# Graph network layer with residual LayerNorm: one more pass takes its x_i from TensorE, picks are made three tails ahead, and four rings change size

## The edit

Pass 16 joins the passes whose x_i comes from TensorE, so that 16 of the 416 gathers are left out and four more expansions are made. VectorE makes the picks of a tail three steps ahead of it and not one, and the ring of picks grows from two tails to four. The ring of dense x goes from five buffers to four, that of node rows and spread lists from four to three, and these are loaded two steps ahead of their use in place of four.

```diff
-    FROM_NODES = [i in (0, 1, 2, 3, 5, 7, 9, 11, 13, 15) for i in range(ITERS)]
+    FROM_NODES = [i in (0, 1, 2, 3, 5, 7, 9, 11, 13, 15, 16) for i in range(ITERS)]
...
-    RING_H, RING_X, RING_B = 15, 5, 3
+    RING_H, RING_X, RING_B = 15, 4, 3
...
-    RING_Z, RING_S, RING_Y, RING_O, RING_E, RING_G, RING_N, RING_P = 3, 2, 7, 2, 2, 3, 4, 4
+    RING_Z, RING_S, RING_Y, RING_O, RING_E, RING_G, RING_N, RING_P = 3, 2, 7, 4, 2, 3, 3, 4
...
                 for s in range(AHEAD - 2, LAST + 5):
-                    while subs < len(SUBS) and SUB_AT[subs] <= s + 4:
+                    while subs < len(SUBS) and SUB_AT[subs] <= s + 2:
                         load_sub(subs)
...
             def dve_step(s):
                 b = TAIL_OF.get(s)
-                ahead = TAIL_OF.get(s + 1)
+                ahead = TAIL_OF.get(s + 3)
```

## The computation

```python
x_j = x[j_idx]
x_i = x[i_idx]
msg = jnp.concatenate([x_i, x_j - x_i], axis=-1)
h = jax.nn.relu(msg @ W1 + b1)      # 64 -> 64
h = jax.nn.relu(h @ W2 + b2)        # 64 -> 128
h = jax.nn.relu(h @ W3 + b3)        # 128 -> 64
m = h @ W4 + b4                     # 64 -> 32
s = jax.ops.segment_sum(m, i_idx, num_segments=N_NODES)
cnt = jax.ops.segment_sum(jnp.ones((m.shape[0],), m.dtype), i_idx, num_segments=N_NODES)
...
x = _layernorm(x + s / jnp.maximum(cnt, 1.0)[:, None], axis=-1)
```

## Baseline

| | |
|---|---|
| time, median of 3 runs | 663.82 us (662.42 to 664.93) |
| the profiled execution: its time, its span | 661.89 us, 660.1 us |
| mean granted clock of TensorE | 0.974 |
| TensorE (PE) busy | 608.1 us, 92% |
| VectorE (DVE) busy | 478.8 us, 73% |
| ScalarE (ACT) busy | 347.3 us, 53% |
| GpSimd (POOL) busy | 430.3 us, 65% |
| PE busy from 200 to 600 us, 600 to 620, 640 to the end | 399.2 of 400, 8.46 of 20, 4.96 of 20.1 |
| POOL busy from 500 to 580 us, 600 to 620, 620 to the end | 60.64 of 80, 9.85 of 20, 0 of 40.1 |

### Profiler output for the unedited kernel

The page is one execution under the profiler, slowest core; times in us unless marked ns, Lnnn a source line. Parts: engine busy times, 40 slices in busy tenths (PEclk is TensorE's granted clock), DMA queues, the critical chain, the costliest instruction groups (busy, mean ns, idle before and its releaser), DMA issues.

```text
span 660.1 us, 9989 instructions
## 1 busy us (share of the span) xinstructions
PE 608.1 (92%) x2977; PEld 212.2 (32%) x2977; DVE 478.8 (73%) x1242; ACT 347.3 (53%) x507; POOL 430.3 (65%) x481
## 2 busy tenths in 40 slices
PE   5998799999999999999999999999999999996671
PEld 1322533333323333233323333332333333231220
DVE  5698425799986666799986677776877768663586
ACT  4777165564556556655665555546455454653220
POOL 3403777777776777777777777777677777777100
PEclk9999599999999999999999999999999999999796
DMA  5314434342345234623552354346336422222122
GB/s 185 111 44 143 132 72 122 91 128 51 78 119 156 55 86 129 155 49 86 134 150 53 86 163 108 83 119 155 84 72 167 111 71 57 71 71 51 33 80 78
DMA packets 53351, 65.85 MB, mean 100 GB/s; under 512 B 10800, under 2 KB 47728, under 8 KB 53296
## 3 DMA queue, kind: packets, MB, share of 16 engines
q1 hardware_dynamic: 31776, 44.08, 21.6%
q0 software_dynamic: 13600, 7.94, 8.4%
q10 hardware_dynamic: 7920, 13.18, 7.4%
HBM read 52.03 MB, written 13.12 MB: 99 GB/s over the span
## 4 chain that ended last, share of the span: by engine, by line
POOL 63%; issue 23%; PE 8%; DVE 2%; ACT 2%; DMA 1%; POOLq 0%; ACTq 0%; DVEq 0%
POOL gathered L715 42%; POOL gathered L718 19%; PE h_ps L519 2%; PE h_ps L502 2%; PE h_ps L528 2%; ACT h L418 1%; POOL pool_mark L701 1%; DMA x_in<-in_xT 1%; DVE picks L956 1%; ACT h L411 1%; PE z_ps L563 0%; DMA gathered<-in_x,dst_of 0%; PE z_ps L560 0%; PE z_ps L569 0%; DVE arena L975 0%
## 5 line engine op out<-in xcount | busy, mean ns | idle before, releaser
L715 POOL DMA_INDIRECT gathered<-in_x,src_of x288 | 283.6, 985 | 89.8 <-issue 89.5
L418 ACT ACTIVATE h<-h_ps,w_sb 128x928 f32<-128x928 f32 (+1 forms) x144 | 151.7, 1054 | 217.7 <-PE h_ps L519 217.7
L519 PE MATMUL h_ps<-h,w_sb 64*128 64x464 f32 (+1 forms) x576 | 155.2, 615 | 5.0 <-ACT h L418 3.8
L718 POOL DMA_INDIRECT gathered<-in_x,dst_of x128 | 127.2, 994 | 43.7 <-issue 43.7
L528 PE MATMUL h_ps<-h,w_sb 128*64 128x464 f32 (+1 forms) x576 | 146.8, 588 | 2.0 <-ACT h L427 1.7
L411 ACT ACTIVATE h<-h_ps,w_sb 128x928 f32<-128x928 f32 (+1 forms) x72 | 75.9, 1054 | 51.9 <-PE h_ps L510 35.9
L956 DVE TENSOR_SCALAR picks<-node_of_col,rel_of 127x352 f32<-127x352 f32 x288 | 100.0, 408 | 0.0
L965 DVE STREAM_TRANSPOSE arena<-z_ps 128x352 f32<-128x352 f32 x72 | 38.4, 534 | 69.3 <-PE z_ps L569 69.0
L427 ACT ACTIVATE h<-h_ps,w_sb 128x464 f32<-128x464 f32 x108 | 69.7, 645 | 12.1 <-PE h_ps L528 12.0
L519 PEld LDWEIGHTS h_ps<-h,w_sb 64*128 64x128 f32 x576 | 45.3, 187 | 64.9 <-issue 39.6
L502 PE MATMUL h_ps<-x_in,w_sb 64*128 64x464 f32 x216 | 57.4, 609 | 6.7 <-DMA x_in<-in_xT 6.7
(11 more groups left out here) (117 smaller groups left out, 515.5 us busy)
## 6 DMA issues: line engine op xcount, KB each, us to landing
out<-arena SPq DMA_DIRECT2D x72, 176.0 KB, 2.1
x_in<-in_xT ACTq DMA_DIRECT2D x54, 232.0 KB
x_block<-in_x_blocks SPq DMA_DIRECT2D x72, 174.0 KB
spread<-lists_of_groups SPq DMA_DIRECT2D x40, 256.0 KB
x_nodes<-in_x_groups SPq DMA_DIRECT2D x40, 174.0 KB
gathered<-in_x,src_of POOLq DMA_INDIRECT x288
gathered<-in_x,dst_of POOLq DMA_INDIRECT x128
z_e<-in_dst_rows SPq DMA_DIRECT2D x1, 489.0 KB, 4.4
```

Source lines behind the costliest of these rows:

```text
L418: act.activation(h2[:, u, :, 0:n], h2_ps[:, :, 0:n], ACT.Relu, bias=b2).then_inc(h2_ready, 1)
L519: pe.matmul(h2_ps[:, j, 0:n], w2[64 * j:64 * j + 64, :], h1[64 * j:64 * j + 64, o % 2, u, 0:n], start=True, stop=True).then_inc(h2_done, 1)
L715: pool.indirect_dma_start(gathered[:, i % RING_G, 0, t, :], None, x[:, :], bass.IndirectOffsetOnAxis(src_of[:, g:g + 1], 0)).then_inc(tile ...
L718: pool.indirect_dma_start(gathered[:, i % RING_G, 1, t, :], None, x[:, :], bass.IndirectOffsetOnAxis(dst_of[:, g:g + 1], 0)).then_inc(tile ...
```

## Timing with the edit

The edit saved 1.2% of the run time.

Both kernels ran on the same chip, four runs each: 656.27 us median after (655.73 to 657.65), 664.38 us before (662.42 to 666.45). The ratio is 0.9881, with a 95% interval from 0.9846 to 0.9916, so the change makes the kernel 1.2% faster. The profiled execution after took 655.73 us, with a span of 654.0 us, 6.1 us less than the span before. The medians lie 8.1 us apart, more than the profiled spans, since the profiled execution before (661.9 us) was faster than the median of its kernel.

The account below looks back on a forecast made before the run. With GpSimd's gathers out of the way, TensorE was taken to become the limit. Gains of 2.8 (start of pass 17), 1.5 (clock) and 1.6 (picks) sum to 5.9 us, from 663.8 to 657.9; predicted 658.0 us, 80% between 652.5 and 663.5.

Parts of the forecast that it names:

- The wait ahead of pass 17 goes: Before the last pass: the last gather lands near 593.6 instead of 615.0 us, so TensorE's whole 11.26 us wait goes.
- Four expansions cost TensorE 4.9 us: On TensorE before the last pass: four new expansions at 1.2 us each add 4.9 us together.
- The fourth list at the branch costs 3.5 us: At the start: the fourth load, issued only after the first expansion near 70.0 us, makes TensorE wait 3.5 us.
- The clock stays up: 1.5 us: In pass 17: without the pause, first matmuls take 1.13 instead of 2.08 us, next ones shorten too, gaining 1.5 us.
- Picks ahead shorten two tails: 1.6 us: In two of the last tails: picks made three ahead leave them, and TensorE's loop lets about 1.6 us through.
- The strongest way to a slower kernel: At 44 expansions: late lists cost 0.3 us or more each, 13 us in all, ending near 671 us; slower 0.09.

## Afterwards

### Why the prediction was right, and where two of its terms were off

The main cause of the 1.2%: before, TensorE stood still for 11.3 us ahead of the last pass (17), because GpSimd's chain of gathers ended only at 612.9 us. Leaving out 16 of 416 gathers takes that chain off the end. With this one line changed and nothing else, the kernel took 653.5 us against 666.4 us on the same chip, a ratio of 0.980 (0.978 to 0.982), and 7.8 us between the profiled spans (most executions before took longer than the profiled one); with everything of the change but this line it took 661.8 us, and a wait of 10.1 us stood ahead of the last pass again. The change as made keeps less of it, 6.1 us between the profiled spans, because a list that arrives late at the start costs TensorE 4.4 us.

The forecast was 658.0 us, from 652.5 to 663.5, and faster. Measured were 656.3 us, and 6.1 us between the profiled spans where 5.9 had been summed. Between the medians lie 8.1 us; the 2.0 us beyond the spans come from the kernel before, whose median of 664.4 us lies 2.5 us above its profiled execution (after, the median lies 0.5 us above), and no term of the sum stood for them. Step by step:

- **The wait ahead of pass 17 goes, since the last rows land near 593.6 us.** The wait went, though the gathers ended only 17.4 us earlier (595.5 against 612.9 us) where 21.4 had been reckoned. Gathers and their gaps fell by 19.8 us; most gathers cost 1.24 us with their gap, less than the mean of 1.34 that had been taken. GpSimd's short marking instructions between the gathers took 9.5 us in place of 6.9, which makes up the rest; why they did stays open. It did not matter: VectorE came to the rows 15 us later.
- **Four expansions cost TensorE 4.9 us.** Too much. Between passes 14 and 16 its lag behind the kernel before grew from 4.45 to 8.34 us, so they cost 3.9 us. The 1.2 us for each was a mean that held the four expansions at the branch, which ran at half the clock: 1.99 us there against 1.13 for an ordinary one, or 4.5 us for four. The other 0.6 us has two parts. What follows an expansion starts 1.06 us after it, and the three new ones between passes 15 and 16 cost just that (29.43 us from layer 1 to layer 1 in place of 26.25). The fourth, ahead of pass 15, cost 0.7 us (30.14 in place of 29.43), since it filled a gap of 0.3 us in which TensorE had waited for ScalarE.
- **The fourth list at the branch costs 3.5 us.** After the branch on the input check, near 66 us, VectorE makes its matrices from four lists of slots before it goes on; with three buffers the fourth list can be loaded only once the first expansion has given one back. Right in mechanism, too small. The load took 4.7 us from its issue to VectorE's use, where 3 to 4 had been guessed with no row behind it, TensorE waited 6.2 us in place of 0.7, and restarted 5.1 us later. Between passes 2 and 3 it made up 0.6 us, and 4.4 us stayed to the end. That 0.6 us is not the list's: the whole change with four buffers of lists, not held up at the branch, made it up as well (0.6 us late at pass 2, level at pass 3). It seems to go with the picks made three tails ahead: with picks made one ahead 0.3 us was made up there with pass 16 alone, and nothing with three buffers of lists (5.2 us late at both passes). Why is not shown. Only by luck do the two misses cancel: 4.9 + 3.5 = 8.4 us were forecast, and pass 16 came 8.3 us late. The run of the whole change with four buffers of lists, whose last pass started 4.45 us earlier (609.00 against 613.45 us), tells the two apart.
- **The clock stays up: 1.5 us.** Right, 1.40 us. Before, after that wait the granted clock was 0.50 (1.2 GHz) from 610 to 615 us and 0.57 from 615 to 620; after, it is 1.00 (2.4 GHz) throughout, and the first matmul group of pass 17 takes 1.13 us in place of 2.08.
- **Picks ahead shorten two tails: 1.6 us.** Picks are the one-hot matrices that VectorE makes for a tail, the end of a block. Right, 1.58 us. The wait for VectorE ahead of the last two tails fell from 1.47 to 0.68 us, and they start 3.0 us after one another in place of 3.8.
- **The strongest way to a slower kernel, lists that come late at each of 44 expansions, did not happen.** VectorE waited for lists four times: 6.5 us at the branch, then 2.33, 2.35 and 0.25 us before 115 us. The last three show in no wait of TensorE: its only wait for VectorE there is 1.13 us, and it is as long before. After 115 us VectorE waits for no list.

What the change leaves on the table: its ring of lists gives back 4.4 us of span that pass 16 had won. With pass 16 moved and three buffers of lists, loaded two steps ahead, the kernel took 659.0 us, against 653.5 us with pass 16 alone on the same chip. The whole change with four buffers of lists, loaded four steps ahead, took 652.0 us there, with a span of 649.7 us against 654.0 us for the change as made. Before the change the smaller ring would have cost nothing at the end, since TensorE's wait for GpSimd's gathers took the delay in: without pass 16, TensorE came 5.1 us later to the last pass and waited there all the same.

### What to carry to other kernels

Where an engine waits at the end of the trace for another, that wait takes in the delays that it has had before. Once a change takes the wait away, what was lost at the start shows at the end (here 4.4 us), so a smaller ring that was free before is to be priced anew, at the place where its first buffer comes back. A mean over a group of rows is no price for a new instruction where part of the group ran at another clock: take a row from the stretch in which the new one will run.

### What the runs showed of the hardware

A long pause costs TensorE a varying amount in its clock. After 11.26 us of idling the three matmul groups of pass 17 took 2.08, 1.55 and 1.13 us in the profile before; after 10.12 us of it, without pass 16, the same groups took 2.08, 1.95 and 1.86 us. TensorE's windows of that kernel (columns: stretch, length, busy time of PE, PEld, DVE, ACT and POOL, granted clock, DMA share, GB/s):

```profile
610.00:615.00 5.00, 0.27 (x2) 0.00 (x0) 0.00 (x0) 0.65 (x1) 3.78 (x5) 0.70 0.10 13
615.00:620.00 5.00, 0.00 (x0) 0.00 (x0) 1.01 (x1) 0.00 (x0) 1.44 (x2) 0.50 0.11 9
620.00:625.00 5.00, 4.62 (x9) 1.77 (x10) 3.93 (x11) 0.79 (x1) 0.00 (x0) 0.50 0.23 65
625.00:630.00 5.00, 5.00 (x29) 1.18 (x27) 1.68 (x5) 1.47 (x4) 0.00 (x0) 0.94 0.02 7
```

The clock fell to 0.50 during the pause and stayed there until 625 us, through 4.6 us of matmuls. Against no pause (5.22 us from layer 1 to layer 2) that cost 2.5 us (7.76 us), against 1.4 us before. The Trainium skill, in "TensorE: Matmul & The Clock Gate", Part 1, calls the number of slow matmuls after a cold start run-variable; these two executions, of two kernels and after a pause in mid-run, are in line with that.

The branch shows the same. From the fourth expansion, the last before the dense items go on, to layer 1 of pass 0 the same instructions took 9.8 us in the kernel before and in the kernel after, 11.1 us with pass 16 alone and 11.0 us in the whole change with four buffers of lists. From 80 to 85 us the granted clock was 1.00 before and 0.74 with pass 16 alone.

The two kernels whose last pass waits for GpSimd's gathers also scatter more. The times of the kernel before on one chip went from 661.6 to 667.3 us in eight runs, and those without pass 16 from 660.7 to 665.4 in five, while each of the three kernels with pass 16 beside them stayed within 2.4 us over four runs. In both, the longer times come with the lower mean clock (0.967 to 0.969 against 0.973 to 0.976), as a longer pause and a slower restart would give, but no profile of the kernel before at the lower clock is there to show it. The one pair of profiles that bears on it has the gathers end 3.8 us apart (612.9 and 616.7 us); that this is the whole of the scatter was not shown.
